# A graph layer and a routed expert layer on one core: which additions wait, where the weights' second parts are made, and two reorderings

**Trace summary.** The page is one execution under the profiler, slowest core; times in us unless marked ns, Lnnn a source line. Parts: engine busy times, 40 slices in busy tenths (PEclk is TensorE's granted clock), DMA queues, the critical chain, the costliest instruction groups (busy, mean ns, idle before and its releaser), DMA issues.

```text
span 168.1 us, 3574 instructions
## 1 busy us (share of the span) xinstructions
PE 144.9 (86%) x1146; PEld 99.4 (59%) x1149; DVE 130.9 (78%) x317; ACT 90.9 (54%) x224; POOL 41.4 (25%) x57
## 2 busy tenths in 40 slices
PE   2968899999999999989999999899968999987500
PEld 1446677888788757546735444445957886875100
DVE  1899999999999789996469388399759999895100
ACT  3278777777788784013314506903588896653100
POOL 8300000000000000000000900078204877618550
PEclk9999999999999999999999999999999999999975
DMA  4999999994000000000000003335890986543874
GB/s 90 324 350 254 349 375 368 366 364 166 4 0 4 6 0 6 0 0 4 0 0 0 4 0 125 125 101 159 275 388 15 191 170 101 95 66 48 107 106 62
DMA packets 15355, 21.72 MB, mean 129 GB/s; under 512 B 2942, under 2 KB 7808, under 8 KB 15332
## 3 DMA queue, kind: packets, MB, share of 16 engines
q1 hardware_dynamic: 12994, 16.02, 28.7%
q0 software_dynamic: 2240, 5.24, 17.6%
q10 hardware_dynamic: 98, 0.17, 0.3%
HBM read 15.19 MB, written 6.23 MB: 127 GB/s over the span
## 4 chain that ended last, share of the span: by engine, by line
PE 45%; DVE 26%; ACT 9%; issue 7%; DMA 6%; POOL 2%; POOLq 1%; DVEq 0%; ACTq 0%
DVE ring L752 11%; PE bank L1560 9%; PE bank L1793 7%; DMA out<-at,to_i 6%; PE bank L1535 4%; PE bank L1886 3%; PE bank L1681 3%; PE bank L1889 2%; PE bank L1481 2%; PE bank L1819 2%; PE bank L1525 2%; DVE stats L1088 2%; PE bank L1848 2%; DVE x_sb L1082 2%; DVE ring L900 2%
## 5 line engine op out<-in xcount | busy, mean ns | idle before, releaser
L1560 PE MATMUL bank<-ring 128*128 128x110 bf16 x324 | 30.0, 222 | 3.9 <-DVE ring L752 2.7
L752 DVE TENSOR_TENSOR ring<-iota_slots,lo 128x1024 bf16<-128x1024 f16 (+1 forms) x41 | 27.4, 669 | 0.0
L1560 PEld LDWEIGHTS bank<-ring 128*128 128x128 bf16 x324 | 19.7, 98 | 11.9 <-issue 5.9
L658 POOL CAST at_r<-ew 128x1024 fp32r<-128x1024 f32 x4 | 4.6, 1183 | 83.6 <-PE bank L1810 83.6
L1266 ACT CAST at<-bank 128x400 f32 (+1 forms) x41 | 20.6, 503 | 7.5 <-PE bank L1566 6.7
L752 DVE TENSOR_TENSOR ring<-iota_dst,key 128x880 bf16<-128x880 f16 (+1 forms) x41 | 24.4, 594 | 0.0
L672 POOL DMA_INDIRECT out<-at,to_i x10 | 19.0, 1898 | 19.8 <-DVE at L1135 8.8
L1793 PE MATMUL bank<-wd3t_sb,at 128*128 128x512 f32 x40 | 17.9, 598 | 0.7 <-ACT at L1365 0.7
L1681 PE MATMUL bank<-at,ring 128*128 128x512 bf16 (+1 forms) x89 | 16.7, 343 | 0.1
L661 POOL DMA_INDIRECT ring<-x_rows,from_i x10 | 12.7, 1269 | 15.5 <-DMA x_rows<-at 12.8
L1886 PE MATMUL bank<-xnt_r,at_r 128*128 128x320 f32 x64 | 12.9, 323 | 2.9 <-DVE ring L1127 2.6
(11 more groups left out here) (226 smaller groups left out, 267.0 us busy)
## 6 DMA issues: line engine op xcount, KB each, us to landing
ew<-in_w SPq DMA_DIRECT2D x16, 512.0 KB, 9.5
x_sb<-in_x SPq DMA_DIRECT2D x9, 256.0 KB, 5.0
out<-x_sb SPq DMA_DIRECT2D x9, 256.0 KB, 4.4
wd3t_sb<-in_Wd3T SPq DMA_DIRECT2D x1, 512.0 KB, 5.3
x_rows<-xn SPq DMA_DIRECT2D x1, 512.0 KB, 2.8
x_rows<-at SPq DMA_DIRECT2D x1, 512.0 KB, 2.8
w1t_sb<-in_W1T SPq DMA_DIRECT2D x1, 256.0 KB, 4.5
bd_sb<-in_bd SPq DMA_DIRECT2D x1, 256.0 KB, 4.5
```

The source lines that it names most:

```text
L752: last = v.tensor_tensor(hot[:, slot, 0:tiles].rearrange("p t (n a) -> p t n a", a=2), lanes[:, 0:n].rearrange("p (n a) -> p n a", a=2).un ...
L1560: last = mm(to, hot_src[:, j, t], hot_dst[:, j, t], start=(t == 0 and not ends), stop=(first and t == tiles - 1), skip_group_check=not ends)
```

**Starting point.**

- median of 3 runs: 169.47 us (169.32 to 170.09)
- the profiled execution's own time: 169.9 us
- its span in the trace: 168.1 us, mean granted clock 0.982
- busy in the span: PE, DVE, ACT, POOL: 144.9, 130.9, 90.9, 41.4 us
- last chain by engine: PE 45%, DVE 26%, ACT 9%, issue 7%, DMA 6%

**Task.**

```python
def reference(x, src, dst, ...):
    x = x + gnn(_layernorm(x), edge_index, ...)      # two GCN layers, then
                                                     # relu(z@Wd1), relu(y@Wd2), y@Wd3
    x = x + ffn(_layernorm(x), expert_weights, expert_indices, w1, w2)
    ...
def ffn(x, ...):
    ...
    for e in range(NUM_EXPERTS):
        h = gelu(xg @ w1[e]); y = where(bin_ids == e, h @ w2[e], y)
    out = zeros((T, hs)).at[token_ids].add(w * y)    # each token gets two additions
```

**Change tried.** Five things are moved or altered.

1. `early` is now: the token's other expert is higher, and it is either in the same team or it is expert 4 or 5 (`FREE` = TEAM + 2 = 6). Such assignments of team 0 are ranked first, so they are never in team 0's tail, and additions 4 and 5 no longer wait for that tail. The ranking has one instruction fewer in `in_turn`, two new ones on `team`, and two fewer on `one_team` and `below`.
2. On VectorE `scale_sum1(0)` stands ahead of the six instructions that judge the loads and set `path_i`.
3. On ScalarE half 0 of `finish_y2(1)` stands ahead of `take_deviations(1)`, half 1 behind it, and `decode3` waits for each half just ahead of its product.
4. The four second parts of the weights of experts 0 and 1 stand one by one behind the decoder work of chunks 3 to 6, before in pairs behind chunks 5 and 7.
5. `up_rest(2)` moves out of the expert loop, ahead of the sum of chunk 8. `sum_rows` of chunks 7 and 8 move into the branch of the sparse path; the dense branch, which these inputs don't take, sums them too.

```diff
-                    if e >= TEAM:
+                    if e >= FREE:
                         pool.wait_ge(s_added_more, 16 * (e // TEAM))
...
-            for i, k in enumerate((0, 1, 0)):
-                v.scalar_tensor_tensor(in_turn[:, :, i], gif[:, :, 1 - k], 1.0, gif[:, :, k], ALU.add, ALU.is_equal)
+            for k in range(TOPK):
+                v.scalar_tensor_tensor(in_turn[:, :, k], gif[:, :, 1 - k], 1.0, gif[:, :, k], ALU.add, ALU.is_equal)
...
-            late, early = in_turn[:, :, 0:TOPK], in_turn[:, :, 1:TOPK + 1]
-            v.tensor_scalar(team[:, :, :], gif[:, :, :], float(TEAM), None, ALU.is_ge)
+            v.tensor_scalar(team[:, :, :], gif[:, :, :], float(TEAM), float(NE - FREE), ALU.is_ge, ALU.mult)
             for k in range(TOPK):
                 last = v.tensor_tensor(below[:, :, k], gif[:, :, k], gif[:, :, 1 - k], ALU.is_lt)
             link(last)
-            link(v.tensor_tensor(one_team[:, :], team[:, :, 0], team[:, :, 1], ALU.is_equal))
-            link(v.tensor_tensor(below[:, :, :], below[:, :, :], one_team[:, :].unsqueeze(2).to_broadcast([P, TC, TOPK]), ALU.mult))
-            link(v.tensor_tensor(below[:, :, :], below[:, :, :], early, ALU.max))
-            early = below[:, :, :]
+            for k in range(TOPK):
+                last = v.scalar_tensor_tensor(team[:, :, k], team[:, :, k], float(FREE), gif[:, :, 1 - k], ALU.add, ALU.is_gt)
+            link(last)
+            link(v.tensor_tensor(below[:, :, :], below[:, :, :], team[:, :, :], ALU.mult))
+            late, early = in_turn[:, :, 0:TOPK], below[:, :, :]
...
+            scale_sum1(0)
             route(v.tensor_reduce(load[:, 0:KINDS], loads[:, :, :], AX.X, ALU.max))
...
             v.tensor_scalar(path_i[:, 1:2], load[0:1, 5:6], 0.0, None, ALU.is_equal).then_inc(s_path, 1)
...
-            scale_sum1(0)
             add_bias(0, 3)
...
-            for c in range(CH - 1):
+            for c in range(CH - 3):
                 sum_rows(c)
...
-                if c == TC + 1:
-                    weights_rest(0)
-                if c == TC + 3:
-                    weights_rest(1)
+                if c >= TC - 1:
+                    weight_rest_of(*divmod(c - TC + 1, 2))
...
+                sum_rows(CH - 3)
+                dve.wait_ge(s_whi_act, 2)
+                up_rest(2)
+                sum_rows(CH - 2)
                 dve.wait_ge(s_slot_weight, 1)
                 gathered_rest(0)
...
-                    if e + 2 < NE:
+                    if 1 <= e < NE - 2:
                         dve.wait_ge(s_whi_act, 2 * (e + 1))
                         up_rest(e + 2)
...
             finish_y1(2)
+            finish_y2(1, (0,))
             take_deviations(1)
-            finish_y2(1)
+            finish_y2(1, (1,))
             finish_y2(2)
...
             def decode3(c):
-                pe.wait_ge(s_y2, 2 * (c * P // 512) + 2)
...
                 for k in range(2):
+                    pe.wait_ge(s_y2, 2 * (c * P // 512) + k + 1)
                     last = mm(bank[4 + c % 4][:, 0:D], y2t[:, k, c * P:(c + 1) * P], wd3t_sb[:, k], start=(k == 0), stop=(k == 1))
```

More of the change, by code:

```diff
@@ L79, in gnn_moe @@
     LISTS = NE + TEAMS
+    FREE = TEAM + 2
     J = TC * TOPK
@@ L287, in gnn_moe @@
         chosen_kind = sb("chosen_kind", [P, J + 1, KINDS, NE], BF16)
-        in_turn = sb("in_turn", [P, TC, TOPK + 1])
+        in_turn = sb("in_turn", [P, TC, TOPK])
         paired = sb("paired", [P, TC, TOPK])
         team = sb("team", [P, TC, TOPK])
-        one_team = sb("one_team", [P, TC])
         below = sb("below", [P, TC, TOPK])
@@ L968, in _ @@
                 v.tensor_scalar(rank_hot[:, j], iota_slots[:, :], rank[:, j:j + 1], None, ALU.is_equal).then_inc(s_rank_hot, 1)
-            route(v.tensor_reduce(load[:, 0:KINDS], loads[:, :, :], AX.X, ALU.max))
-            route(v.tensor_scalar(load[:, 3:4], load[:, 1:2], float(MORE), None, ALU.is_gt))
-            route(v.scalar_tensor_tensor(load[:, 4:5], load[:, 2:3], float(P), load[:, 3:4], ALU.is_gt, ALU.max))
-            route(v.scalar_tensor_tensor(load[:, 5:6], load[:, 0:1], float(SLOTS), load[:, 4:5], ALU.is_gt, ALU.max))
-            v.tensor_copy(path_i[:, 0:1], load[0:1, 5:6]).then_inc(s_path, 1)
-            v.tensor_scalar(path_i[:, 1:2], load[0:1, 5:6], 0.0, None, ALU.is_equal).then_inc(s_path, 1)
             g2 = h_sb[:, :, 0:LAT]
@@ L1010, in _ @@
             scale_sum1(0)
+            route(v.tensor_reduce(load[:, 0:KINDS], loads[:, :, :], AX.X, ALU.max))
+            route(v.tensor_scalar(load[:, 3:4], load[:, 1:2], float(MORE), None, ALU.is_gt))
+            route(v.scalar_tensor_tensor(load[:, 4:5], load[:, 2:3], float(P), load[:, 3:4], ALU.is_gt, ALU.max))
+            route(v.scalar_tensor_tensor(load[:, 5:6], load[:, 0:1], float(SLOTS), load[:, 4:5], ALU.is_gt, ALU.max))
+            v.tensor_copy(path_i[:, 0:1], load[0:1, 5:6]).then_inc(s_path, 1)
+            v.tensor_scalar(path_i[:, 1:2], load[0:1, 5:6], 0.0, None, ALU.is_equal).then_inc(s_path, 1)
             add_bias(0, 3)
@@ L1051, in _, with weight_rest_of @@
             add_bias(CH - 1, CH)
+            def weight_rest_of(e, i):
+                dve.wait_ge(s_whi, 2 * (e + 1))
+                lo = down_lo(e, True) if i else up_lo(e)
+                v.tensor_tensor(lo, weights(e)[i], weights_hi(e)[i].bitcast(F32), ALU.subtract).then_inc(s_wlo, 1)
             def weights_rest(e):
-                dve.wait_ge(s_whi, 2 * (e + 1))
-                for w, hi, lo in zip(weights(e), weights_hi(e), (up_lo(e), down_lo(e, True))):
-                    v.tensor_tensor(lo, w, hi.bitcast(F32), ALU.subtract).then_inc(s_wlo, 1)
+                for i in range(2):
+                    weight_rest_of(e, i)
             def up_rest(e):
@@ L1158, in _ @@
             with dve.If(dense != 0):
-                sum_rows(CH - 1)
+                for c in range(CH - 3, CH):
+                    sum_rows(c)
                 for c in range(TC):
@@ L1359, in finish_y1, with finish_y2 @@
                 nc.scalar.activation(y1t[:, a:a + n], bank[D1_BANK[i]][:, 0:n], ACT.Relu, bias=bd1_sb[:, :]).then_inc(s_y1, 1)
-            def finish_y2(i):
+            def finish_y2(i, ks=(0, 1)):
                 a, n = SPANS[i]
-                for k in range(2):
+                for k in ks:
                     act.wait_ge(s_d2, 2 * i + k + 1)
```

**Forecast.** The prediction took dependent additions to out at the end, and TensorE's waits before them, as the bound. 0.21 + 0.58 + 0.70 + 2.0 = 3.5 us off 169.47 gave 166.0 us; own range 165.3 to 166.6, with rivals 1 and 2 to 167.5.

**After the run.** The kernel now needs 1.6% less time.

| | before | after |
|---|---|---|
| median of 4 runs each, same chip | 169.64 us (169.32 to 170.09) | 167.0 us (166.54 to 167.29) |
| ratio | 1 | 0.984, 95% interval 0.9815 to 0.9865 |
| the profiled execution's own time | 169.9 us | 167.29 us |
| its span, mean granted clock | 168.1 us, 0.982 | 165.5 us, 0.981 |
| busy: PE, DVE, ACT, POOL | 144.9, 130.9, 90.9, 41.4 us | 143.4, 130.3, 91.1, 42.6 us |

The kernel became 2.6 us faster. The forecast was 166.0 us. The sign held and so did the wide range, 165.3 to 167.5, but only because that range takes in rivals 1 and 2: the forecast's own range ended at 166.6, and 167.0 is the price of rival 2. About 0.9 us of the 3.5 us gain did not come.

The account below looks back on a forecast made before the run.

Parts of the forecast that it names:

- rival 1: At the expert loop's start: the fetch becomes the bound and the 0.70 us is lost, giving 166.7 us; chance 0.13.
- rival 2: At the final additions to out: they crowd each other, half of the 2.0 us is lost, 167.0 us; chance 0.11.
- ranking on VectorE: Ahead of the ranking product: one dependent step less on VectorE gains 0.21 us, bounds 0 and 0.32.
- scale_sum1(0) first: Ahead of the first hidden layer's product: scaling before judging the loads removes TensorE's wait, 0.58 us, bounds 0.3 and 0.6.
- half of finish_y2(1) first, with waits by half: Ahead of decode3(4): TensorE's wait of 0.71 us goes, 0.70 counted, lower bound 0; the added waits cost nothing.
- weights' parts, up_rest(2): VectorE in the decoder and first expert turn: moving them gives 0, bounds -0.2 and +0.3 us.
- to the issue of tail 0: Everything ahead of team 0's tail addition: the ranking, scaling and finish_y2 gains together, 1.49 us.
- additions: Kernel's end: additions 4 and 5 no longer wait for tail 0, so tail 1 goes 2.0 us earlier, bounds 1.0 and 2.5.
- the last 18 us are additions: Kernel's end: the last 18 us are not compute but additions to out waiting for one another.
- the gain of 0.70 stands, but thinly: Fetch ahead of the expert loop: gathered rows land with 0.2 and 0.4 us of slack, so 0.70 us is kept.
- VectorE is busy there as before: During the gather issues: VectorE is as busy after the change as before, so moving the weights' parts costs nothing.
- rival 3: First three gathers: GpSimd's issues are held up by weights' parts moved beside them, kernel slower, 171.6 us; chance 0.04.

Follow-up runs that it names:

- again: The changed kernel itself, unaltered, measured once more beside the kernel before: 166.93 us, ratio 0.9828 to the kernel before.
- old_scale: The changed kernel with scale_sum1(0) put back behind the six load instructions on VectorE: 167.89 us, ratio 0.9873 to the kernel before.
- old_y2: The changed kernel with finish_y2(1) whole behind take_deviations(1) on ScalarE again, decode3 still waiting by half: 167.01 us, ratio 0.9832 to the kernel before.
- old_weights: The changed kernel with the weights' second parts in pairs behind chunks 5 and 7 and up_rest(2) back in the expert loop: 167.02 us.
- late_parts: The changed kernel with the weights' second parts moved away from the issues of gathers 1 and 2: 166.08 us, ratio 0.9783 to the kernel before.
- adds_alone: The kernel before with only the new ranking and additions 4 and 5 without their wait: 168.26 us, ratio 0.9914 to the kernel before.
- early_weights: The changed kernel with expert 0's second parts ahead of the first decoder sum, expert 1's behind chunks 3 and 4, up_rest(2) back in the loop: 167.79 us.
- late_old_y2: late_parts with half 0 of finish_y2(1) put back behind the square root on ScalarE: 166.45 us, ratio 0.9819 to the kernel before.

**Why the prediction came out as it did.**

| term | forecast | measured | by |
|---|---|---|---|
| ranking on VectorE | 0.21 | 0.21 | again |
| scale_sum1(0) first | 0.58 | 0.85 | again, old_scale |
| half of finish_y2(1) first, with waits by half | 0.70, kept to the end | 0.86 at decode3(4), of which the order 0.38; all but 0.30 of it lost at the transposes | again, old_y2 |
| weights' parts, up_rest(2) | 0 | 0 against the old order, 0.8 against late_parts | old_weights, late_parts |
| to the issue of tail 0 | 1.49 | 145.67 - 144.18 = 1.49 | again |
| additions | 2.0 | 1.33 | ten traces |

**What bounds the kernel.** The reading "the last 18 us are additions" was short: from tail 0's issue at 145.67 to the end of the span at 168.1 it is 22.4 us. No term used the 18.

**Ranking: right in size.** No bracket is left ahead of the product; 64.62 + 2.40 = 67.02 to 67.12 is the 0.1 that was forecast.

**scale_sum1(0): right mechanism, its size too small.** I took the bracket as an upper bound for the gain (0.3 to 0.6). TensorE's next work came forward by 0.85.

**Waits by half: the larger share, booked under the other edit.** I costed the waits at nothing and put the whole 0.70 down to half 0 going first, though my working let decode3(4) begin on half 0 alone, which only the new waits allow. With the old order of ScalarE (old_y2) they gain 0.48 at decode3(4), and the order adds 0.38. At the head of the decoder they gave a little more: gather 0 came 1.23 us earlier, and ranking and scaling explain only 1.06 of it. From decode1(1) to decode3(0) it is 0.94 us in the kernel before and in adds_alone, and 0.85 in `again`. No cost of the waits is seen: the twenty matmuls of decode3 for chunks 4 to 8 take 8.85 us before and 8.75 in `again`.

**Half of finish_y2(1): the step that failed is "the gain of 0.70 stands, but thinly".** It rested on gather 0 landing 3.4 us after its issue and on the next two following as before. In `again` gather 0 took 4.4 us to land, and its issue 1.94. The slack was also thinner than I read it: in adds_alone, where these issues are as long as before, the third gather landed 3.7 us after its issue, which from 112.30 is 116.0 and not 115.7, for rows wanted at 116.1. So TensorE, which had come forward by 2.10 us at decode3(4), came forward by only 1.54 at the transposes (114.21 to 112.67). It had been 1.24 ahead at decode2(1) (102.08 to 100.84), so 0.30 of the 0.86 was kept. That is rival 1, and its condition came true.

**Weights' parts: the result right by luck, the reason wrong.** The 0 is measured against an order that has fallen just as badly against the gathers (old_weights). The step "VectorE is busy there as before" looked at the busy share. What counted is which instruction VectorE is in when an issue begins. A part has both inputs in SBUF, a decoder sum has one in PSUM. With no part running, gather 0's issue takes 1.16 us (early_weights) and the later ones 0.95. An issue that begins while a part runs is longer by what is left of the part, less 0.11 to 0.14 us:

| gather issued at | part running since | left of it (of 1.22) | issue, beyond 1.16 for gather 0 and 0.95 for others |
|---|---|---|---|
| 108.28, again (gather 0) | 107.97 | 0.91 | 0.78 |
| 110.52, again | 109.70 | 0.40 | 0.29 |
| 112.06, again | 111.43 | 0.59 | 0.46 |
| 108.27, old_y2 (gather 0) | 108.20 | 1.15 | 1.03 |
| 108.27, old_weights (gather 0) | 107.73 | 0.68 | 0.55 |
| 111.56, old_weights | 111.20 | 0.86 | 0.72 |
| 108.25, late_old_y2 (gather 0) | 107.58 | 0.55 | 0.43 |
| 108.16, late_parts (gather 0) | 107.28 | 0.34 | 0.21 |
| 113.55, before | 113.40 | 1.07 | 0.94 |
| 110.98, before | 109.94 | 0.18 | 0.06 |
| 111.11, late_parts | none | 0 | 0.00 |
| 113.61, late_parts | 113.58 | 1.25 (of 1.28) | 0.00 |

The last row doesn't follow: the part's record begins 0.03 us ahead of the issue, the issue took its usual 0.95, and the part 1.28 instead of 1.22. In old_y2 0.07 us were enough to hold the issue up. Probably the issue came first in that one case; no run tests it. A part that begins during an issue doesn't lengthen it: in the kernel before one began 0.43 us into the issue at 109.51, which took 1.17, and one 0.09 us into the issue at 110.98. The additions follow the same rule: in `again` add 5, issued at 149.41 with 1.07 us left of a part, took 2.49 us, 0.94 over the 1.55 of an addition's issue with VectorE idle.

That is the mechanism of rival 3. Its price here was (1.94 + 1.24 + 1.41) - (1.17 + 1.01 + 0.94) = 1.47 us on the third gather, against the 3.9 from which it would have made the kernel slower. The one slow issue of the kernel before, 1.89 us, had the same reason: it began 0.15 us into a part. I had put it down as a spread without a cause.

The Trainium skill (SBUF — State Buffer, Who interferes with whom) has the lock: two SBUF inputs on VectorE against a GpSimd instruction that reads SBUF, and the later one blocks for the whole instruction. The casts beside the parts in early_weights agree. The page infers that descriptor writing isn't hit by such a VectorE instruction, and the table doesn't speak against that: an indirect issue also takes its row numbers from a tile in SBUF (`from_i`), and only a part that was running when the issue began held it up. That fits a wait at the start, as for the reading of the row numbers, but no run here separates that from the writing of descriptors.

**Additions: right mechanism; the term that was mis-sized is add 6's landing.** From tail 0's issue to tail 1's it was 162.22 - 145.67 = 16.55 us before. In the ten traces with the new order it was 14.47 to 15.76, median 15.22: a gain of 1.33 and not 2.0. Add 6 was released by VectorE and went when it was forecast to, 9.0 us behind tail 0 in `again` where the working has 8.9. Its landing was put at 5.3 and measured at 6.0 in the median, which is the missing 0.7. Rival 2 said the additions would crowd each other at a price of 1.0; something of 0.7 is there, within the bound of 6.3 that I had given except in the trace of after (6.5). What makes it so is open.

**The sum.** By the traces 1.49 + 1.33 = 2.8 us. By the medians of the three measurements of the changed kernel, 2.6, 2.8 and 3.0 us. The total to tail 0 was right only by luck, because errors cancelled: the scaling and the waits by half gave more, and the fetch took it back.

**What to carry to other kernels.**

When an engine is freed, ask what it runs into next, and for a fetch take the slow end of its issue, not the fastest landing. Look at which instruction the neighbour engine is in, not at how busy it is: no VectorE instruction with two SBUF inputs should be running when GpSimd begins an indirect DMA issue on the critical path, and none belongs beside its casts. Moving three of them by a few microseconds gave 0.8 us, a share of it by luck. A bracket of idle time on TensorE is no upper bound of what its removal gives: here 0.58 us gave 0.85, because groups of matmuls with no wait between them overlap in the profile, and 0.71 gave 0.86.
